# Expert outputs scaled and added into the output by indirect DMA, in place of a stored copy and a combine stage

### Which function is being tuned?

```python
h = layernorm(x) * (1 + ca) + sa
x = x + ga * attention(h)                      # 16 heads, causal, with a bias by distance
h = layernorm(x) * (1 + cb) + sb
scores = softmax(h @ Wg.T)                     # 8 experts
w, idx = top_k(scores, 2)
gates = (one_hot(idx, 8) * (w / w.sum(-1))[..., None]).sum(1)
h1 = h @ W1[e].T + (h @ A1[e].T) @ B1[e].T + b1[e]
h3 = h @ W3[e].T + (h @ A3[e].T) @ B3[e].T + b3[e]
g = silu(h1) * h3
y_e = g @ W2[e].T + (g @ A2[e].T) @ B2[e].T + b2[e]
x = x + gb * sum_e(gates[:, e] * y_e)
```

### What was edited?

There is no combine stage and no `y_d`. x after the attention is stored into the output itself. A row scattered in the attention stage is 521 wide in place of 258: behind the 256 values stand the token's number, its 8 gates and the 256 values of gb. In the expert stage GpSimd loads these for each tile, scales gb by the tile's gate, multiplies the tile's output with it, and adds it into the output by an indirect DMA that accumulates. The weights of the next expert are prepared over the first two tiles, three of six parts in each; an expert has at least three tiles by count. The low-rank factors are split into high and low parts by GpSimd in batch 0, through memory, and loaded ready. The padding rows are copied from memory to memory, and part of the regions is preset in batch 0.

```diff
+META = 1 + E + C
+ROW = C + META
+LEAST = 3
...
+                for tt in range(TT):
+                    sp.dma_start(rows[:, tt:tt + 1, ROW - C:ROW], mod_d[bass.ds(p, 1), 3 * C:4 * C].partition_broadcast(P)
+                                 ).then_inc(xr_in, 16)
...
-                sp.dma_start(x1_d[p].rearrange("(t p) c -> p t c", p=P), x1[:]).then_inc(x1_kept, 16)
+                sp.dma_start(out[bass.ds(p * T, T), :].rearrange("(t p) c -> p t c", p=P), x1[:]).then_inc(x1_kept, 16)
...
+            def set_pads():
+
+                g.memset(rows[:], 0.0).then_inc(pads_set, 1)
+                pool.wait_ge(pads_set, 1)
+                pool.wait_ge(iotas, 4)
+                g.tensor_copy(rows[:, :, C:C + 1].bitcast(I32), pad_i[:].unsqueeze(2)).then_inc(pads_set, 1)
+                pool.wait_ge(pads_set, 2)
+                pool.dma_start(pad_d.rearrange("(u p) c -> p u c", p=P), rows[:, 0:2, :]).then_inc(preset_in, 16)
+                pool.dma_start(out[B * T:B * T + 2 * FT, :].rearrange("(u p) c -> p u c", p=P), rows[:, :, 0:C]
+                               ).then_inc(preset_in, 16)
+                for e in range(E):
+                    for n in range(1, LEAST):
+                        at = e * REGION + n * FT
+                        pool.dma_start(rows_d[at:at + FT, :].rearrange("(u p) c -> p u c", p=P), rows[:, 2:4, :]
+                                       ).then_inc(preset_in, 16)
+                pool.wait_ge(preset_in, 16 * (2 + E * (LEAST - 1)))
+
+            def cut_low(n, first, width, at_high, at_low):
+
+                flat = rows[:].rearrange("p t c -> p (t c)")
+                given, high = flat[:, 0:width], flat[:, 2 * HID:2 * HID + width]
+                pool.dma_start(given, low_all[:, first:first + width]).then_inc(low_raw_in, 16)
+                pool.wait_ge(low_raw_in, 16 * (n + 1))
+                g.tensor_copy(high.bitcast(F32R), given).then_inc(low_cut, 1)
+                pool.wait_ge(low_cut, 2 * n + 1)
+                g.tensor_tensor(given.bitcast(F32R), given, high, ALU.subtract).then_inc(low_cut, 1)
+                pool.wait_ge(low_cut, 2 * n + 2)
+                for row in at_high:
+                    pool.dma_start(low_d[row, :, first:first + width], high).then_inc(low_out, 16)
+                pool.dma_start(low_d[at_low, :, first:first + width], given).then_inc(low_out, 16)
+                pool.wait_ge(low_out, 48 * (n + 1))
...
-                g.tensor_copy(rows[:, :, C + 1], idxf[:, 0, :]).then_inc(rows_named, 1)
+                g.tensor_tensor(weighed_gates[:], chosen[:].rearrange("p n t e -> p (n t) e"),
+                                gates[:].rearrange("p n t -> p (n t)").unsqueeze(2).to_broadcast([P, 2 * TT, E]), ALU.mult
+                                ).then_inc(gates_set, 1)
+                pool.wait_ge(gates_set, p + 1)
+                g.tensor_tensor(rows[:, :, C + 1:C + 1 + E], weighed_gates[:, 0:TT, :], weighed_gates[:, TT:2 * TT, :], ALU.add
+                                ).then_inc(rows_named, 1)
...
+                if kind == "first":
+                    set_pads()
+                    for n in range(len(LOW_PARTS)):
+                        cut_low(n, *LOW_PARTS[n])
+
+                    pool.sem_inc(rows_free, 1)
...
-                sp.dma_start(low_raw[e % 2][:], low_all[e]).then_inc(low_in[e % 2], 16)
+                for row in range(3):
+                    sp.dma_start(low_parts[e % 2][row * R:(row + 1) * R, :].bitcast(F32), low_d[row, e * R:(e + 1) * R, :]
+                                 ).then_inc(low_in[e % 2], 16)
...
-                sp.dma_start(rows_d[bass.ds(last + e * REGION, FT), :].rearrange("(u p) c -> p u c", p=P), k.padding[:]
-                             ).then_inc(padded, 16)
+                sp.dma_start(rows_d[bass.ds(last + e * REGION, FT), :], pad_d).then_inc(padded, 16)
...
-                sp.dma_start(tile_in[:], rows_d[bass.ds(first_row, FT), :].rearrange("(u p) c -> p u c", p=P)
+                sp.dma_start(tile_x[:], rows_d[bass.ds(first_row, FT), 0:C].rearrange("(u p) c -> p u c", p=P)
...
-                tile(e, base[e], e + 1 < E)
-                with pe.Fori(1, n[e]) as i:
-                    tile(e, base[e] + i, False)
+                for part in range(2):
+                    tile(e, base[e] + part, fold_range(part) if e + 1 < E else ())
+                with pe.Fori(2, n[e]) as i:
...
         @block.scalar
...
-                        if splits:
-                            split_high(e + 1, m - 1)
-                take_high(g + 1)
-                if splits:
-                    split_high(e + 1, 4)
-                    split_high(e + 1, 5)
-                    if e == 0:
-                        low_high(2)
-
-            low_high(0)
+                        if m - 1 < len(splits):
+                            split_high(e + 1, splits[m - 1])
...
-                dve.wait_ge(y_gone, g + 1)
...
-                v.tensor_scalar(second[:], names[:, :, 1], float(e), float(B * T), ALU.not_equal, ALU.mult
-                                ).then_inc(second_done, 1)
-                dve.wait_ge(second_done, g + 1)
-                v.tensor_tensor(goal[:], second[:], names[:, :, 0], ALU.add).then_inc(goal_set, 1)
...
+                dve.wait_ge(y_scaled, g + 1)
                 for u in range(2):
-                    ins = v.tensor_tensor(y_sb[:, u, :], yb[u][:, 0:C], b2_rows[:, e, :], ALU.add)
+                    ins = v.tensor_tensor(y_mid[:, u, :], yb[u][:, 0:C], b2_rows[:, e, :], ALU.add)
                 ins.then_inc(y_read, 1)
...
-            def scatter(t):
-
-                pool.wait_ge(goal_set, t + 1)
+            def load_meta(first_row):
+
+                pool.dma_start(tile_m[:], rows_d[bass.ds(first_row, FT), C:ROW].rearrange("(u p) c -> p u c", p=P)
+                               ).then_inc(meta_in, 16)
+
+            def split_low(e, j):
+
+                i = e % 2
+                pool.wait_ge(split_hi, 6 * e + j + 1)
+                return g.tensor_tensor(w_lo[i][:, j, :], raw[i][:, j, :], w_hi[i][:, j, :].bitcast(F32), ALU.subtract)
+
+            def tile(e, t, first_row, splits, very_first=False):
+
+                if not very_first:
+                    pool.wait_ge(y_kept, 32 * t)
+                    pool.nop(nofuse=True)
+                load_meta(first_row)
+                for j in splits:
+                    ins = split_low(e + 1, j)
+                    if j == 5:
+                        ins.then_inc(split_done, 1)
+                pool.wait_ge(meta_in, 16 * t + 16)
+                pool.nop(nofuse=True)
+                for u in range(2):
+                    ins = g.tensor_scalar(tile_m[:, u, 1 + E:META], tile_m[:, u, 1 + E:META], tile_m[:, u, 1 + e:2 + e], None, ALU.mult)
+                ins.then_inc(scale_set, 1)
+                pool.wait_ge(scale_set, t + 1)
                 pool.wait_ge(y_read, t + 2)
                 pool.nop(nofuse=True)
+                g.tensor_tensor(y_sb[:], y_mid[:], tile_m[:, :, 1 + E:META], ALU.mult).then_inc(y_scaled, 1)
+                pool.wait_ge(y_scaled, t + 2)
+                pool.nop(nofuse=True)
                 for u in range(2):
-                    g.indirect_dma_start(y_d, bass.IndirectOffsetOnAxis(ap=goal[:, u:u + 1].bitcast(U32), axis=0),
-                                         y_sb[:, u, :], None).then_inc(y_kept, 16)
-                pool.wait_ge(y_kept, 32 * t + 32)
-                pool.sem_inc(y_gone, 1)
-
+                    g.indirect_dma_start(out, bass.IndirectOffsetOnAxis(ap=tile_m[:, u, 0:1].bitcast(U32), axis=0),
+                                         y_sb[:, u, :], None, compute_op=ALU.add).then_inc(y_kept, 16)
+
+            pool.sem_inc(y_scaled, 1)
+            pool.wait_ge(padded, 16 * E)
             for e in range(E):
-                scatter(base[e])
-                if e + 1 < E:
-
-                    i = (e + 1) % 2
-                    for j in range(6):
-                        pool.wait_ge(split_hi, 6 * (e + 1) + j + 1)
-                        ins = g.tensor_tensor(w_lo[i][:, j, :], raw[i][:, j, :], w_hi[i][:, j, :].bitcast(F32), ALU.subtract)
-                    ins.then_inc(split_done, 1)
-                with pool.Fori(1, n[e]) as i:
-                    scatter(base[e] + i)
-
-                if e + 3 < E:
-                    pool.wait_ge(split_done, e + 2)
-                    low_low(pool, g, e + 3)
-                    pool.wait_ge(low_done, e + 4)
-
-
-def combine(nc, sem, y_d, out, k):
...
+                for part in range(2):
+                    tile(e, base[e] + part, e * REGION + part * FT, fold_range(part) if e + 1 < E else (),
+                         very_first=(e == 0 and part == 0))
+                with pool.Fori(2, n[e]) as i:
+                    tile(e, base[e] + i, i * FT + e * REGION, ())
+            pool.wait_ge(y_kept, 32 * base[E])
...
-    low_all = np.zeros((E, 3, LOWROWS // 3, LOWCOLS), low.dtype)
-    low_all[:, :, 0:R, :] = low[:, None]
```

(100 more changed lines are left out.)

165 lines of the change are left out of this document (32 added, 133 removed).

### Where does the old version spend its time?

One profiled execution on the slowest core, in us unless ns is written; L12 is line 12 of the kernel. 1 busy time (PEld: TensorE's weight loads), 2 busy tenths in 40 slices (PEclk: granted clock), 3 DMA queues, 4 the chain that ended last, 5 costly groups with the idle time before them and its releaser, 6 DMA issues. The chain is left out here.

```text
span 1187.4 us, 22513 instructions
## 1 busy us (share of the span) xinstructions
PE 934.9 (79%) x6666; PEld 747.5 (63%) x6666; DVE 743.9 (63%) x2272; ACT 613.2 (52%) x1348; POOL 323.3 (27%) x325
## 2 busy tenths in 40 slices
PE   5696997988979979899897505889888889999900
PEld 2264665755756657566675404778788888889900
DVE  3785775776667767577675305666656576665538
ACT  2284775775757757588675003443434435344422
POOL 1020223224132242232214020434525254432100
PEclk9898998999999989899999555999999999999955
DMA  6658545665467554674641137344141413212257
GB/s 210 119 85 194 109 98 126 124 124 138 94 124 151 114 135 85 133 164 91 140 85 36 50 118 240 127 141 127 60 159 36 158 58 107 76 39 87 80 174 259
DMA packets 89240, 141.73 MB, mean 119 GB/s; under 512 B 11220, under 2 KB 56533, under 8 KB 87246
## 3 DMA queue, kind: packets, MB, share of 16 engines
q1 hardware_dynamic: 76334, 116.99, 40.9%
q0 software_dynamic: 6432, 17.64, 4.1%
q10 hardware_dynamic: 6400, 6.31, 1.7%
HBM read 93.80 MB, written 47.10 MB: 119 GB/s over the span
## 5 line engine op out<-in xcount | busy, mean ns | idle before, releaser
L621 ACT ACTIVATE probs<-s_bank,neg_max 128x512 f32<-128x512 f32 (+3 forms) x512 | 254.9, 540 | 113.2 <-DVE neg_max L902 106.6
L902 DVE CUSTOM_DVE_ANT_0 s_bank<-s_bank,bias_w 128x512 f32<-128x512 f32 (+3 forms) x512 | 241.2, 511 | 42.6 <-PE s_bank L456 30.5
L477 PE MATMUL t_bank<-ident,probs 128*128 128x128 f32 x1280 | 214.1, 283 | 16.8 <-DVE probs_t L911 9.2
L456 PE MATMUL s_bank<-k_st,q_st 128*128 128x512 f32 (+3 forms) x512 | 175.7, 386 | 48.7 <-DMA k_st<-qk_d 22.5
L1222 PE MATMUL h_bank<-x_hi,w_hi 128*128 128x256 f32 x560 | 166.9, 298 | 29.2 <-DVE x_lo L1346 27.7
L477 PEld LDWEIGHTS t_bank<-ident,probs 128*128 128x128 f32 x1280 | 148.9, 145 | 51.3 <-issue 16.1
L1285 ACT ACTIVATE silu<-h_bank,b 128x256 f32<-128x256 f32 x140 | 66.4, 475 | 197.1 <-PE h_bank L1222 196.4
L1222 PE MATMUL h_bank<-x_lo,w_hi 128*128 128x256 f32 x560 | 164.5, 294 | 0.0
L1222 PE MATMUL h_bank<-x_hi,w_lo 128*128 128x256 f32 x560 | 164.2, 293 | 0.0
L630 ACT COPY probs_t<-t_bank 128x512 f32<-128x512 f32 (+1 forms) x256 | 124.0, 484 | 62.6 <-PE t_bank L477 62.5
L456 PEld LDWEIGHTS s_bank<-k_st,q_st 128*128 128x128 f32 x512 | 90.6, 198 | 96.2 <-ACT probs L621 56.9
(11 more groups left out here) (188 smaller groups left out, 1561.5 us busy)
## 6 DMA issues: line engine op xcount, KB each, us to landing
q_st<-qk_d SPq DMA_DIRECT2D x128, 128.0 KB, 4.6
k_st<-qk_d SPq DMA_DIRECT2D x128, 128.0 KB, 4.5
raw<-in_w_all SPq DMA_DIRECT2D x8, 1536.0 KB, 9.9
tile_in<-rows_d SPq DMA_DIRECT2D x36, 258.0 KB
qk_d<-part_hi SPq DMA_DIRECT2D x32, 256.0 KB, 5.7
qk_d<-part_lo SPq DMA_DIRECT2D x32, 256.0 KB, 5.9
y<-y_d SPq DMA_DIRECT2D x16, 512.0 KB, 7.9
low_raw<-in_low_all SPq DMA_DIRECT2D x8, 864.0 KB, 6.1
```

The lines of the kernel that those rows point to most:

```text
L456: mm = pe.matmul(s_bank[n % 4][:, col:col + w], q_st[m][:, hl, j * P:(j + 1) * P], k_st[m][:, hl // 2, 0:w], start=True, stop=True)
L477: mm = pe.transpose(t_bank[n % 2][:, col:col + P], probs[h % 4][:, src:src + P], k.ident[:])
L621: nc.scalar.activation(probs[i % 4][:, P_AT[j]:P_AT[j] + w], s_bank[(3 * i + slot) % 4][:, col:col + w], ACT.Exp, bias=neg_max[:, i % 4, j ...
L902: v.tensor_tensor_reduce(s, s, k.bias_w[:, i, T - w:T], -1.0, BIG, ALU.add, ALU.min, neg_max[:, i % 4, j:j + 1]).then_inc(biased, 1)
```

### How long did it take before?

| | before |
|---|---|
| median time, us | 1187.12 |
| profiled execution, us | 1189.12 |
| its span, us | 1187.4 |
| mean granted TensorE clock | 0.907 |
| TensorE matmuls, busy us (share of the span) | 934.9 (79%) |
| TensorE weight loads | 747.5 (63%) |
| VectorE | 743.9 (63%) |
| ScalarE | 613.2 (52%) |
| GpSimd | 323.3 (27%) |
| moved by DMA | 141.73 MB |

### Faster or slower?

Change in run time: +8.4%.

The changed kernel takes 1289.0 us (median of 4 runs, 1283.89 to 1296.08) against 1189.69 us (1184.15 to 1193.82; a fourth run is added to the three above): 1.084 times as long, 95% interval 1.077 to 1.092. It is 8.4% slower. Its profiled execution took 1291.89 us, with a span of 1290.2 us.

A forecast was written before the change was run, and what follows sets the result against it. The expert stage was taken as bound by TensorE, with GpSimd limiting plain tiles after the change. 1187 - 49 + 50 - 28 + 5 = 1165 us; predicted 1168 us, 8 times in 10 between 1135 and 1212 us.

The forecast's parts named there:

- The combine stage: End of the kernel: combine goes, the last tile needs a multiply, two issues and a landing; end near 1138 us, 49 us gained.
- GpSimd becomes the limit: Expert stage, plain tiles: serial GpSimd chain of some 11.5 us exceeds TensorE's 8.97 us; some 20 of 35 tiles, 50 us lost.
- A gain from preparing over two tiles: Expert changes: six subtractions, 7.84 us, halved over two tiles and partly hidden behind the load; 2 us for 14 tiles, 28 us.
- The start of the stage: Expert stage start: loses the factors' split but waits for padding copied in wider rows; 5 us lost; batch 0 work hidden.
- The way to the other side: Expert stage: adding scatter lands 2 us later, GpSimd slows VectorE; chain 14 us, another 50 to 60 us lost, about 1215 us.

The follow-up runs named there:

- the kernel with the short chain: Changed kernel with tile load one tile ahead on SyncE's queue, and scaling and subtractions before the landing wait: 1150.41 us, 0.963 times the kernel before.

### Why was the prediction wrong?

Forecast were 1168 us, faster; measured 1289 us, 8.4% slower. The main cause is the serial chain that the change puts on GpSimd for every tile: scale, multiply, two adding scatters, their landing, the next tile's load, one after the other, 14.9 us in the mean where the kernel before took 11.3 us from tile to tile. With the load issued one tile ahead by SyncE's queue, and the scaling and the subtractions put in front of the wait for the landing, the kernel took 1150.4 us, 0.963 times the kernel before (the reordered kernel below); as written, 1.084 times.

The forecast's sum gave 22 us less than before, the spans show 102.8 us more. Of these 125 us, 99 lie in the tiles (22 us lost were taken, 121.0 measured), 23.5 at the start of the stage and 2.3 at its end.

**The combine stage: right.** The prediction took 49 us for its removal. From the last tile's scatter to the end the kernel had 55.6 us and has 8.9 us now, 46.7 us gained.

**GpSimd becomes the limit: right in kind, and this is the step that failed in size.** The prediction put the chain of a tile at some 11.5 us. The shortest interval between the scatters of two tiles is 13.5 us, and the mean of 34 is 14.9 us (506.2 us in all). For a late, undisturbed tile of 13.84 us the terms compare so: two issues with the hand-over before them, taken as 3 us from the plain scatter of the kernel before, took 4.33; landing, taken as 2.5, took 3.01; load, taken as 2.9, took 3.35; the scalings with their hand-over and the multiply, taken as some 3.1, took 3.15. That is 2.3 us, and 34 times it is 78 us. The adding form makes most of it: with a plain write in its place the kernel took 1233.5 us, and issues and landing were 2.0 us shorter. The mean is another 1 us longer, 36 us in all: tiles with subtractions take 15 us, and in eight plain tiles between 849 and 1081 us the landing or the load was waited for 4.2 to 5.5 us in place of some 3.0 and 2.6. Loads of the next weights run there too; that they are the reason is read from the coincidence, no run isolates it. A chain in which everything waits for the thing before it has no slack for this: each such microsecond lengthened the tile.

**A gain from preparing over two tiles: not there.** The prediction credited 28 us, because the halved subtractions would hide behind the load. The subtractions (3.7 us) did cover the load, but the interval of such tiles was GpSimd's too: 15.02 us in the median. Only with the chain shortened did the tiles gain: in the reordered kernel the 34 intervals come to 364.8 us, 20.4 less than before, though tiles with preparation took 13.31 us there and plain ones 9.14. How much of the 20.4 is the new preparation was not isolated; TensorE's granted clock was also higher there (1.00 against 0.96 of full speed). Nor did every other tile of the kernel before run at 8.97 us: its mean interval was 11.3 us. By the prediction's own 11.5 us, all 34 intervals would have come to 391 us, about the 385.2 us of before; it was the 3.4 us on top of each that made 115 us of loss, not the 50 us lost in some 20 plain tiles and the 28 us gained that the prediction set against each other.

**The start of the stage: too small.** 5 us were taken, and the added work in batch 0, the first batch of the attention stage, was taken as hidden. The first scatter of a tile came 28.5 us later. Of this the last batch's destinations, the places to which its rows are scattered, were ready 12.6 us later (697.4 against 684.8 us). The 16 preset writes of 521 KB are part of that: without them the first batch's logits came 13.1 us sooner, the attention stage ended 6.2 us sooner and the first scatter of a tile came 7.2 us sooner, though the one run's time, 1289.7 us, shows no gain. The other 15.9 us lie between those destinations and the first tile's scatter, read from the traces alone: the stage began 3 us later, the first rows were loaded 7 us later still, of which 4 us lie behind the wider padding writes, and their tile took 6 us longer; the reasons of the rest stay open.

**The way to the other side: the right one, too mild.** The prediction named an adding scatter that lands 2 us later and a chain of 14 us, with 1215 us. The chain was that long and longer, but the adding form's 2.0 us were 1.2 us of issue and 0.8 us of landing. The time set beside it was too small by its own terms: 2.5 us more than 11.5 in each of 35 tiles is 87 us, not 50 to 60, and gives some 1250 us. That GpSimd's operations slow VectorE's was at most a lesser part: VectorE mostly waited, 180.4 us for GpSimd to have taken the previous tile's output, and its busy time fell.

Why the landing has to be waited for is told by the Trainium skill, DMA: Bandwidth & Descriptors, Rules for kernel authors: an accumulating DMA reads its destination and writes it later, so that another write which lands in between is lost, and the earlier DMA's semaphore is to be waited for. No run here left that wait out. The same section's rule to issue a DMA early, compute, and wait late agrees with two runs: 1206.1 us with the load alone ahead, 1150.4 us with the scaling and the subtractions under the landing too, against 1289.0 us.

### What carries over to other kernels?

When work moves to an engine that idles, write its waits for one tile in a row, from event to event, and compare the whole length with the pace of the limiting engine: GpSimd was 27% busy before and 39% busy after, and still set the pace, because it waited in turn for a landing, a load and itself. What decided here was the order: load the next tile's data before the wait, and put what needs no result of the landing under it. Price an operation in the form in which it will run; a plain scatter's row was no price for an adding one.

### What did the runs show of the hardware that was not expected?

- An adding indirect DMA of 128 rows of 1 KB held GpSimd for 1.6 us, where the plain one held it for 0.96 us in the kernel before and 1.05 us in the changed kernel with a plain write (means of 70). Its landing was waited for 3.01 us in place of 2.17 us in the late tiles shown. Groups of the kernel after, expert stage: line, engine, operation, tiles, count | busy us, mean ns | idle us before it and what ended that:

```profile
L1418 POOL DMA_INDIRECT out_x<-y_sb,tile_m x70 | 112.7, 1609 | 38.2 <-POOL y_sb L1414 27.7 <-issue 10.5
...
L1387 POOL DMA_DIRECT2D tile_m<-rows_d x34 | 27.0, 793 | 107.3 <-DMA out_x<-y_sb,tile_m 99.2 <-issue 8.1
```

- A plain load issued by GpSimd held it for 0.79 us, which the second line shows; SyncE's queue issued the row loads in 0.38 to 0.43 us each, and no engine that computes is held for them.
- TensorE's granted clock was lower where TensorE waited more. In the expert stage of the changed kernel it fell again and again from its 2.4 GHz level to that of 1.2 GHz, 0.85 of full speed in the mean, with TensorE busy for 377 of 500 us; in the kernel with the short chain it stayed at 2.4 GHz, with 339 of 360 us. Stretch, its length, PE busy us (instructions), granted clock, DMA share, GB/s, first the kernel after, then that one:

```profile
780.00:1280.00 500.00, 377.13 (x2584) 0.85 0.37 74
```

```profile
780.00:1140.00 360.00, 338.58 (x2607) 1.00 0.48 103
```

The lower clock did not set the pace of the changed kernel: GpSimd waited 0.2 us in all for the outputs that come from TensorE through VectorE.
